# Quantised FFN: row work moved to GpSimd, the PSUM output scaled by ScalarE

## The diff under test

On VectorE the stage keeps the row statistics, the maxima, the scales and the gate times up product. GpSimd takes the addition of the norm's epsilon, the normalisation (h), the rounding of h (qf, before on ScalarE), and the scales yscale and oscale. The output, before one VectorE operation that read PSUM, scaled and added x, becomes two: ScalarE scales PSUM into x4, and GpSimd adds x in x4. The down matmul now waits for ScalarE's scaling alone. The order of the steps changes on VectorE, ScalarE and TensorE; on TensorE xqT's transposes now stand ahead of both groups of hqT's.

```diff
--- before.py
+++ after.py
@@ -1055,8 +1055,10 @@
     gumax_done = sem2("gumax_done")
     guscale_done = sem2("guscale_done")
     guround_done = sem2("guround_done")
+    oscale_done = sem2("oscale_done")
     down2_done = sem2("down2_done")
     x4_done = sem2("x4_done")
+    drained = sem2("drained")
     stored = sem2("stored")
 
     psProj, psScore, psProbT, psTx, psOut, psGx, psMean = bank[0], bank[1:3], bank[3], bank[4], bank[5], bank[6], bank[7]
@@ -1165,24 +1167,22 @@
         def d_stats(t, u):
             norm_stats(dve, lnq, entry(x[:], t, u), t, u)
 
-        def d_h(t, u):
-            dve.wait_ge(qf_done[u], t)
-            normalise(dve, lnq, h[:, u], entry(x[:], t, u), t, u)
-
         def d_aggr(t, u):
-            norm_aggr(dve, lnq, t, u, LN_EPS)
+            dve.wait_ge(lnq.h_done[u], t)
+            dve.wait_ge(lnq.stats_done[u], t + 1)
+            dve.bn_aggr(lnq.mv[:, u], lnq.stats[:, u]).then_inc(lnq.mv_done[u], 1)
 
         def d_hmax(t, u):
             dve.wait_ge(lnq.h_done[u], t + 1)
+            dve.wait_ge(qf_done[u], t)
             dve.tensor_reduce(hmax[:, u, 0:1], h[:, u], AX.X, ALU.max, apply_absolute_value=True).then_inc(hmax_done[u], 1)
 
         def d_hscale(t, u):
             dve.wait_ge(hmax_done[u], 3 * t + 1)
+            dve.wait_ge(qscale_done[u], t)
             dve.tensor_scalar(hmax[:, u, 1:2], hmax[:, u, 0:1], 1.0 / 127.0, Q_EPS, ALU.mult, ALU.add).then_inc(hmax_done[u], 1)
             dve.wait_ge(hmax_done[u], 3 * t + 2)
             dve.reciprocal(hmax[:, u, 2:3], hmax[:, u, 1:2]).then_inc(hmax_done[u], 1)
-            dve.wait_ge(silu2_done[u], 2 * t)
-            dve.tensor_scalar(yscale[:, u], wscale[:, 0:3], hmax[:, u, 1:2], None, ALU.mult).then_inc(qscale_done[u], 1)
 
         def d_gu(k):
             def stage(t, u):
@@ -1201,20 +1201,14 @@
 
             dve.wait_ge(gumax_done[u], t + 1)
             dve.wait_ge(qscale_done[u], t + 1)
+            dve.wait_ge(oscale_done[u], t)
             dve.tensor_scalar(gus[:, u, 1:2], gus[:, u, 0:1], yscale[:, u, 2:3], Q_EPS, ALU.mult, ALU.add).then_inc(guscale_done[u], 1)
-            dve.wait_ge(guscale_done[u], 4 * t + 1)
+            dve.wait_ge(guscale_done[u], 3 * t + 1)
             dve.reciprocal(gus[:, u, 2:3], gus[:, u, 1:2]).then_inc(guscale_done[u], 1)
-            dve.tensor_scalar(oscale[:, u:u + 1], gus[:, u, 1:2], wscale[:, 3:4], None, ALU.mult).then_inc(guscale_done[u], 1)
-            dve.wait_ge(guscale_done[u], 4 * t + 3)
+            dve.wait_ge(guscale_done[u], 3 * t + 2)
             dve.tensor_scalar(gus[:, u, 3:4], gus[:, u, 2:3], yscale[:, u, 1:2], None, ALU.mult).then_inc(guscale_done[u], 1)
 
-        def d_x4(t, u):
-            dve.wait_ge(down2_done[u], t + 1)
-            dve.wait_ge(stored[u], 16 * t)
-            dve.scalar_tensor_tensor(out=x4[:, u], in0=psDown[:, 0:D], scalar=oscale[:, u:u + 1], in1=entry(x[:], t, u),
-                                     op0=ALU.mult, op1=ALU.add).then_inc(x4_done[u], 1)
-
-        steps(dve, NB, [(0, d_stats), (1, d_h), (0, d_aggr), (3, d_gumax), (1, d_hmax), (3, d_guscale), (1, d_hscale), (2, d_gu(1)), (2, d_gu(0)), (4, d_x4)])
+        steps(dve, NB, [(0, d_stats), (1, d_hmax), (0, d_aggr), (3, d_gumax), (1, d_hscale), (3, d_guscale), (2, d_gu(1)), (2, d_gu(0))])
 
     @block.gpsimd
     def _(pool):
@@ -1251,9 +1245,36 @@
         steps(pool, NB, [(0, c_rstd), (0, c_gather), (2, c_prob), (5, of_pairs(c_trstd)), (6, c_xc)])
 
         def d_rstd(t, u):
+            pool.wait_ge(lnq.mv_done[u], t + 1)
+            pool.wait_ge(lnq.rstd_done[u], t)
+            pool.tensor_scalar(lnq.ve[:, u:u + 1], lnq.mv[:, u, 1:2], LN_EPS, None, ALU.add).then_inc(lnq.ve_done[u], 1)
             norm_rstd(pool, lnq, half, t, u)
 
-        steps(pool, NB, [(0, d_rstd)])
+        def d_h(t, u):
+            pool.wait_ge(qf_done[u], t)
+            pool.wait_ge(hmax_done[u], 3 * t)
+            normalise(pool, lnq, h[:, u], entry(x[:], t, u), t, u)
+
+        def d_qf(t, u):
+            pool.wait_ge(hmax_done[u], 3 * t + 3)
+            pool.wait_ge(xqT_done[u], t)
+            pool.tensor_scalar(qf[:, u], h[:, u], hmax[:, u, 2:3], ROUND, ALU.mult, ALU.add).then_inc(qf_done[u], 1)
+
+        def d_yscale(t, u):
+            pool.wait_ge(silu2_done[u], 2 * t)
+            pool.wait_ge(guscale_done[u], 3 * t)
+            pool.tensor_scalar(yscale[:, u], wscale[:, 0:3], hmax[:, u, 1:2], None, ALU.mult).then_inc(qscale_done[u], 1)
+
+        def d_oscale(t, u):
+            pool.wait_ge(guscale_done[u], 3 * t + 1)
+            pool.wait_ge(drained[u], t)
+            pool.tensor_scalar(oscale[:, u:u + 1], gus[:, u, 1:2], wscale[:, 3:4], None, ALU.mult).then_inc(oscale_done[u], 1)
+
+        def d_x4(t, u):
+            pool.wait_ge(drained[u], t + 1)
+            pool.tensor_tensor(x4[:, u], x4[:, u], entry(x[:], t, u), ALU.add).then_inc(x4_done[u], 1)
+
+        steps(pool, NB, [(0, d_rstd), (0, d_h), (1, d_qf), (1, d_yscale), (3, d_oscale), (4, d_x4)])
 
     @block.scalar
     def _(act):
@@ -1306,18 +1327,14 @@
         def d_silu(k):
             def stage(t, u):
                 act.wait_ge(gate_done[u], t + 1)
+                act.wait_ge(qscale_done[u], t + 1)
                 act.wait_ge(hqT_done[u], 2 * t)
                 act.activation(silu2[:, u, k * 512:(k + 1) * 512], psGate[k][:, :], ACT.Silu, scale=yscale[:, u, 0:1]).then_inc(silu2_done[u], 1)
             return stage
 
         def d_round(t, u):
-            act.wait_ge(guscale_done[u], 4 * t + 4)
+            act.wait_ge(guscale_done[u], 3 * t + 3)
             act.activation(silu2[:, u], gu[:, u], ACT.Identity, bias=roundc[:, 0:1], scale=gus[:, u, 3:4]).then_inc(guround_done[u], 1)
-
-        def d_qf(t, u):
-            act.wait_ge(qscale_done[u], t + 1)
-            act.wait_ge(xqT_done[u], t)
-            act.activation(qf[:, u], h[:, u], ACT.Identity, bias=roundc[:, 0:1], scale=hmax[:, u, 2:3]).then_inc(qf_done[u], 1)
 
         def d_xqT(t, u):
             act.wait_ge(xqT_done[u], t + 1)
@@ -1332,8 +1349,14 @@
                                bias=roundc[:, 1:2]).then_inc(hqT_copied[u], 1)
             return stage
 
+        def d_drain(t, u):
+            act.wait_ge(down2_done[u], t + 1)
+            act.wait_ge(oscale_done[u], t + 1)
+            act.wait_ge(stored[u], 16 * t)
+            act.activation(x4[:, u], psDown[:, 0:D], ACT.Identity, scale=oscale[:, u:u + 1]).then_inc(drained[u], 1)
+
         act.wait_ge(late_set, 4)
-        steps(act, NB, [(3, d_hqT(1)), (3, d_hqT(0)), (1, d_silu(1)), (1, d_silu(0)), (2, d_round), (0, d_qf), (0, d_xqT)])
+        steps(act, NB, [(4, d_drain), (3, d_hqT(1)), (3, d_hqT(0)), (1, d_silu(1)), (1, d_silu(0)), (2, d_round), (0, d_xqT)])
 
     @block.tensor
     def _(pe):
@@ -1432,12 +1455,12 @@
 
         def d_down(t, u):
             pe.wait_ge(hqT_copied[u], 2 * t + 2)
-            pe.wait_ge(x4_done[1 - u], t + u)
+            pe.wait_ge(drained[1 - u], t + u)
             for c in range(IC):
                 mm = pe.matmul(psDown[:, 0:D], hqT[:, u, c], wq[:, 2, c * D:(c + 1) * D], start=(c == 0), stop=(c == IC - 1))
             mm.then_inc(down2_done[u], 1)
 
-        steps(pe, NB, [(1, d_up), (3, d_down), (2, d_hqT(1)), (0, d_xqT), (2, d_hqT(0)), (0, d_gate)])
+        steps(pe, NB, [(1, d_up), (3, d_down), (0, d_xqT), (2, d_hqT(1)), (2, d_hqT(0)), (0, d_gate)])
 
 
 # ---- launch ----
```

## What the kernel has to compute

```python
x = x + xattn0(layernorm(x), ctx_2048)      # retention-like attention
x = x + ffn0(layernorm(x))                  # mixture of 8 experts, top 2, and a shared one
x = x + xattn1(layernorm(x), ctx_2048)      # softmax cross attention over channels
x = x + ffn1(layernorm(x))                  # the quantised FFN, where the change acts

def quant_weight(w):
    scale = mean(abs(w)) + 1e-5
    return clip(round(w / scale), -1, 1), scale

def quant_act(x):                            # one scale for each row
    s = max(abs(x), axis=-1, keepdims=True) / 127 + 1e-5
    return clip(round(x / s), -128, 127), s

def qlinear(x, w):
    wq, ws = quant_weight(w)
    xq, xs = quant_act(x)
    return einsum('bsi,oi->bso', xq, wq) * xs * ws

def ffn1(x):                                 # x: (16, 128, 256), inner width 1024
    gate = silu(qlinear(x, w_gate))
    up = qlinear(x, w_up)
    return qlinear(gate * up, w_down)
```

## Where the time went without the edit

| | before |
|---|---|
| median of 3 runs | 506.62 us (503.13 to 509.3) |
| profiled execution, its own time | 498.65 us |
| span of its profile | 496.7 us |
| mean granted TensorE clock | 0.927 of full speed |
| PE busy | 395.0 us (80%) |
| DVE busy | 328.8 us (66%) |
| ACT busy | 245.7 us (49%) |
| POOL busy | 200.9 us (40%) |

### Profiler output for the unedited kernel

The page is one execution under the profiler, slowest core; times in us unless marked ns, Lnnn a source line. Parts: engine busy times, 40 slices in busy tenths (PEclk is TensorE's granted clock), DMA queues, the critical chain, the costliest instruction groups (busy, mean ns, idle before and its releaser), DMA issues. The chain is left out here.

```text
span 496.7 us, 8826 instructions
## 1 busy us (share of the span) xinstructions
PE 395.0 (80%) x2415; PEld 327.7 (66%) x2423; DVE 328.8 (66%) x1005; ACT 245.7 (49%) x620; POOL 200.9 (40%) x274
## 2 busy tenths in 40 slices
PE   3788758787898999989999980588889646878784
PEld 3677646565697999979999970366768413555542
DVE  2443237998667454558699532478887849999983
ACT  1444324444232333445555540465657337989894
POOL 4445449999304775000000005888975511101000
PEclk9999886999769999999999995698989959999999
DMA  6454310111874523373343422221200000000010
GB/s 190 123 157 132 96 50 24 36 31 38 239 203 150 192 104 117 132 251 118 109 130 114 125 70 73 85 64 44 62 24 1 0 1 10 24 23 32 22 34 32
DMA packets 41032, 43.02 MB, mean 87 GB/s; under 512 B 4618, under 2 KB 38266, under 8 KB 40602
## 3 DMA queue, kind: packets, MB, share of 16 engines
q1 hardware_dynamic: 34346, 26.65, 18.0%
q0 software_dynamic: 3328, 9.06, 5.7%
q10 hardware_dynamic: 3312, 6.75, 4.5%
HBM read 25.93 MB, written 16.52 MB: 85 GB/s over the span
## 5 line engine op out<-in xcount | busy, mean ns | idle before, releaser
L754 ACT ACTIVATE silu_g<-bank 128x176 f32<-128x176 f32 x71 | 22.6, 318 | 64.3 <-PE bank L895 64.2
L895 PE MATMUL bank<-wu_hi,h_hi 128*128 (+1 forms) x142 | 50.8, 358 | 1.1 <-DVE h_lo L568 1.1
L552 DVE TENSOR_TENSOR act_f<-silu_g,bank 128x176 f32<-128x176 f32 x71 | 23.8, 336 | 38.9 <-ACT silu_g L754 38.6
L895 PE MATMUL bank<-wu_hi,h_lo 128*128 (+1 forms) x142 | 46.5, 328 | 0.0
L895 PE MATMUL bank<-wu_lo,h_hi 128*128 (+1 forms) x142 | 46.4, 327 | 0.0
L913 PE MATMUL bank<-wd_hi,act_hi 88*128 (+1 forms) x142 | 45.7, 322 | 0.3 <-issue 0.2
L682 POOL DMA_INDIRECT pairs<-late_w,place x32 | 30.9, 967 | 30.3 <-DVE place L539 20.8
L1221 POOL MEMSET roundc<- 128x1 f32 x1 | 0.1, 99 | 106.4 <-POOLq L84 106.4
L913 PE MATMUL bank<-wd_lo,act_hi 88*128 (+1 forms) x142 | 39.6, 279 | 0.0
L913 PE MATMUL bank<-wd_hi,act_lo 88*128 (+1 forms) x142 | 39.6, 279 | 0.0
L124 POOL TENSOR_TENSOR ln_quant_rstd<-ln_quant_ve,half 128x1 f32<-128x1 f32 x16 | 8.8, 550 | 66.0 <-DVE ln_quant_ve L119 66.0
(11 more groups left out here) (203 smaller groups left out, 1223.9 us busy)
## 6 DMA issues: line engine op xcount, KB each, us to landing
pairs<-xg SPq DMA_DIRECT2D x3, 1664.0 KB, 14.9
xg<-pairs SPq DMA_DIRECT2D x39, 128.0 KB, 2.2
routed<-yg SPq DMA_DIRECT2D x39, 128.0 KB, 1.7
late_w<-in_wpack ACTq DMA_DIRECT2D x20, 176.0 KB
x<-in_x SPq DMA_DIRECT2D x16, 128.0 KB, 2.6
late_w<-in_ctxT SPq DMA_DIRECT2D x16, 128.0 KB, 2.4
kept<-in_ctx SPq DMA_DIRECT2D x1, 2048.0 KB
out<-x SPq DMA_DIRECT2D x16, 128.0 KB, 1.7
```

Source lines behind the costliest of these rows:

```text
L552: dve.tensor_tensor(act_f[:, u], silu_g[:, u], psU[u][:, HE:2 * HE], ALU.mult).then_inc(act_done, 1)
L754: act.activation(silu_g[:, u], psU[u][:, 0:HE], ACT.Silu).then_inc(silu_done, 1)
L895: mm = pe.matmul(psU[u][:, 0:2 * HE], xt[:, c], gate_up(wt, c, e), start=(n == 0), stop=(n == 5))
```

## A guess before measuring

Rounding, TensorE's transposes and gate matmuls, and silu were to bound a turn at about 4.55 us; 6.5 us saved over fourteen turns, less 1.5 and 0.8 us at the edges, net about 4.2, gave 502.5 us, range 496.5 to 509.

## On the chip

Change in run time: +0.72%.

Over 20 runs of each, the changed kernel takes 506.92 us (median) and the kernel before 503.36 us. The ratio is 1.0072, with a 95% interval of 1.0039 to 1.0105: slower by 0.7%. Some executions of either kernel run slower as a whole at a lower granted clock, the profiled one of the changed kernel (510.47 us) among them; the medians take in all 20, the ratios leave the slow ones out.

What follows compares the result with a forecast made beforehand.

Steps and rivals of the forecast that it cites:

- the gain forecast for the loop: Last stage's loop: a turn falls from 5.0 to about 4.55 us, fourteen full turns giving 6.5 us back.
- VectorE is relieved and stops being the limit: Loop, VectorE: loses h, x4 and three small operations, some 1.2 us after overlap, falling from 4.78 to about 3.6 us.
- ScalarE's scaling costs what xqT costs: Loop, ScalarE: scaling 256 columns out of PSUM priced at 474 ns; with qf's 594 ns gone, about 4.25 us a turn.
- TensorE's new order ends ScalarE's 0.53 us of idling ahead of xqT and brings a turn of about 4.55 us: Loop, the main gain: 0.53 us of idling goes; rounding 1.24, transposes and gate matmuls about 2.1, silu 1.2 us limit next.
- GpSimd's operations come to 3.3 us a turn, which fits: Loop, GpSimd: h, qf and the addition at 725 ns each, power 550 ns, small ones 0.2 us each; 3.3 us fits.
- It would end slower if GpSimd needed over 1.2 us for each of three operations on 256 columns: Loop, GpSimd beside busy VectorE: turn past 5.2 us, time near 513 us; slower by over 1% given 0.15.
- The start of the stage costs 1.5 us: Start of the last stage: first qf comes after a second h on GpSimd, about 1.5 us later.
- The end of the stage costs 0.8 us: Last block: a scaling and a 0.73 us addition instead of one 0.48 us operation, 0.8 us more.

## Review

### Why the prediction was wrong

**The main cause.** The change made the kernel slower (506.92 against 503.36 us, ratio 1.0072) because the gain forecast for the loop did not come: a ring of waits of 5.17 us a turn took the place of the 5.02 us a turn of before, while the start and the end of the stage grew by 3.7 us. The ring is GpSimd's residual addition (x4), then behind it in GpSimd's list the norm's epsilon, power and h, and qf, the rounding of h; then TensorE's transposes of qf, ScalarE's copy of them (xqT) and ScalarE's scaling of the output, for which the next x4 waits. Inside it the norm h takes 1240 ns on GpSimd. Three runs show it. With x4 moved a turn later in GpSimd's list and not one operation altered, the turn fell to 4.44 to 4.58 us. With h's subtract and multiply replaced by multiply and add (which is not the norm, but takes 553 ns, 0.69 us less), it fell to 4.44 to 4.48 us. With h put back on VectorE it fell to 4.44 us, and the ratio to the kernel before was 0.9888 (0.9814 to 0.9962).

Step by step:

- *VectorE is relieved and stops being the limit.* Right in kind: its busy share fell from 95% to 75%. The size was less than forecast: from 4.78 to 3.89 us a turn, 0.89 us where 1.2 was forecast, which cost nothing here.
- *ScalarE's scaling costs what xqT costs.* Right: 472 ns against 474.
- *TensorE's new order ends ScalarE's 0.53 us of idling ahead of xqT and brings a turn of about 4.55 us, set by rounding, transposes, gate matmuls and silu.* The idling grew to 0.89 us instead. The path is real: with h back on VectorE the turn was 4.44 us and the chain held just these, with ScalarE busy for 39.50 of 40 us beside it. It was not the next limit, since the ring was longer. And the order alone is not a gain: with nothing else changed in the kernel before it made the turn 5.14 us, because TensorE's other transposes then wait behind those of qf, and qf stands behind the rounding on ScalarE.
- *GpSimd's operations come to 3.3 us a turn, which fits.* This is the step that failed, twice. First in size: they come to 3.86 us, above all because h, priced at the 725 ns of a two-input addition, took 1240 ns; qf, priced alike, took only 481 ns, and the three small ones 0.84 us instead of 0.6. Second in kind: even 3.86 us is well below 5.17 us, so a sum of one engine's work did not answer the question. What counted was how long the way is from one operation of GpSimd, out through other engines, back to the next. The prediction never closed that loop, although the diff shows it: x4 last in GpSimd's list, the scaling behind xqT in ScalarE's. The second error weighs more. With 725 ns for h and for qf the ring would be 5.17 less 0.52 plus 0.24, about 4.9 us, an estimate; so the loop closed at the prediction's own prices would already have taken most of the gain. With the true 3.86 us the sum would still have said "fits".
- *It would end slower if GpSimd needed over 1.2 us for each of three operations on 256 columns, as its turn would then pass 5.2 us.* It ended slower by another way. Only h took as much; the addition took 724 and qf 481 ns. The sum does not come out either: three times 1.2, 0.55 and 0.6 us make 4.75 us. The 5.17 us measured is a turn of the ring, in which GpSimd is busy for 73% of the time; that it lies near 5.2 is luck.
- *The start of the stage costs 1.5 us, as the first qf waits for a second h on GpSimd.* It cost 2.1 us (15.4 against 13.3 us from the first statistics to the first rounding); the first qf itself came 3.1 us later (6.23 against 3.17 us). With h on VectorE the start took 13.5 us, so 2.0 of the 2.1 us are h on GpSimd. With h as multiply and add it took 14.5 us, so 0.9 of them are the slow pair of operations.
- *The end of the stage costs 0.8 us.* It cost 1.5 us (10.2 against 8.7 us from the last rounding to the end). The scaling and the addition, with the hand-over between them, explain 0.8 us: 503.88 - 502.61 = 1.27 us from the start of the scaling to the end of the addition, against 0.48 us for the one operation before. The other 0.7 us come behind the last addition (4.5 us from its end to the end of the span, against 3.8 us). In that stretch SyncE's last wait for TensorE's queue takes 0.8 us against 0.2 us. All five kernels with the scaling on ScalarE and the addition on GpSimd had the same 10.1 to 10.2 us. What makes that end longer was not tested.

The sum. The forecast was 6.5 us off the turns and 2.3 us on the edges. In the profiles the 15 turns rose by 0.7 us and the edges by 3.7 us, 4.4 us in all; the timed ratio makes it 3.6 us. The turns rose by less than 15 times 0.15 us because those at both ends are not steady: the first two and the last two distances between roundings add up to 5.49 + 4.45 + 4.47 + 3.15 = 17.56 us, against 18.48 us before.

**What the profile told that the shares did not.** Before, VectorE at 95% was nearly the limit. After, no engine passes 82%, and the row that gives it away is the group of xqT on ScalarE: idle 21.3 us for TensorE's transposes, which themselves waited for qf on GpSimd, which was at work on another block's h. Before, that idling was 9.1 us.

### What to carry to other kernels

When work moves to a less busy engine, adding up that engine's operations is only half of the check. Write down the ring: from its first operation of a turn, through whatever it feeds on other engines, back to the operation of its own that waits for them, in list order, with in-order waits counted. An operation that waits for another engine's late result (here the residual addition) belongs in the list where its input has long been there, one turn later if the buffers allow it; here that alone turned 5.17 us into about 4.5 us. And price each moved operation by a row with its own pair of operations, not by its columns: on GpSimd, subtract and multiply took 1240 ns where multiply and add took 553 ns.

### What was not expected of the hardware

GpSimd's tensor_scalar on 128 x 256 float32 costs by its pair of operations. Multiply and add took 481 ns with a scalar from SBUF and a constant (qf), and 553 ns with two scalars from SBUF. Subtract and multiply took 1240 ns with two scalars from SBUF (h) and 1169 ns with one and a constant. The step from the start of h to the start of the next operation on GpSimd agrees: 1.32 us for subtract and multiply, 0.64 us for multiply and add. It is no contention with VectorE: all 16 took the same time, the first ones too, with VectorE idle beside them:

```profile
413.30 1.24 POOL L129 TENSOR_SCALAR h_late<-x,ln_quant_mv,ln_quant_rstd 128x256 f32<-128x256 f32 x1 [0.21 <-POOL ln_quant_rstd L124]
414.57 0.42 DVE L1178 TENSOR_REDUCE hmax<-h_late 128x1 f32<-128x256 f32 x1 [1.83 <-POOL h_late L129]
```

The Trainium skill, GPSIMD Engine Reference, section 4.1 (Engine selection), has GpSimd about twice as slow as VectorE for two inputs and roughly at line rate for one. The trace agrees for qf (481 ns, against 398 ns for VectorE's h on as many columns), and disagrees for h, which has one tensor input and takes 3.1 times VectorE's 398 ns. For two inputs it shows 724 ns for GpSimd's addition beside 476 ns for the VectorE operation that scaled and added in one, 1.5 times, but no VectorE addition of the same form. Whether the subtraction or its place as the first of the two makes it slow was not tested; a norm written as a multiplication and an addition of a scalar prepared beforehand would need one more small operation and was not tried here.
